# Moving stages by a few places in the five engine orders of a two-layer attention and expert kernel, around GpSimd's key copies

## The edit

Only the orders are edited; each stage keeps its code, its work and its waits. VectorE: the mix weights (W_mix) move from ahead of R0.0 to ahead of R1.1, W_gate to after R0.1, F_ln.4 from the first statistics to ahead of R0.0. GpSimd: F_r.1 moves ahead of K0.0, A0 and A1 ahead of K3.1, A2 and A3 ahead of K0.2. SyncE: the load of four square weights (W_sq) comes second instead of tenth, the contexts of groups 1 and 2 earlier, the bias and gate weights later. TensorE and ScalarE: W_sq comes right after W_qkv, and the zero matmuls are 14 stages with 36 matmuls where there were 6 with 21. Behind group 2 all five orders differ by a few places up to the end (E, N, Z, J, C, D stages by up to ten or so). The heads of the five orders:

```diff
--- before.py
+++ after.py
@@ -69,86 +69,87 @@
 PE_ORDER = """
-    F_ctx.0 W_qkv.0 Z2.0 F_k.0 Z3.0 F_v.0 Z8.0 F_T.0 W_sq.0 F_q.0 Z3.0 S0.0 F_ctx.1 Z2.0 F_k.1 Z3.0 F_ctx.2 S1.0
-    T0.0 F_k.2 T1.0 V0.0 F_T.1 V1.0 F_q.1 T2.0 S0.1 T3.0 O0.0 F_T.2 Y0.0 F_q.2 V2.0 V3.0 T0.1 S1.1 O1.0 F_v.1
-    Y1.0 T1.1 W_small.0 V0.1 F_ctx.3 V1.1 S0.2 O0.1 T2.1 F_k.3 Y0.1 T3.1 W0.0 V2.1 V3.1 W1.0 T0.2 O1.1 S1.2 Y1.1
-    F_v.2 B_T.0 T1.2 B_gate.0 W2.0 V0.2 F_ctx.4 V1.2 T2.2 W3.0 O0.2 F_k.4 Y0.2 T3.2 W4.0 V2.2 V3.2 F_T.3 W5.0
...
+    F_ctx.0 Z5.0 W_qkv.0 W_sq.0 Z2.0 F_k.0 Z3.0 F_v.0 Z7.0 F_T.0 Z2.0 F_q.0 Z2.0 F_ctx.1 S0.0 F_k.1 Z3.0 F_ctx.2
+    Z2.0 F_k.2 S1.0 F_T.1 T0.0 F_q.1 T1.0 V0.0 Z1.0 V1.0 S0.1 F_T.2 O0.0 T2.0 Y0.0 F_q.2 T3.0 V2.0 Z1.0 V3.0 T0.1
+    F_v.1 O1.0 S1.1 T1.1 Y1.0 Z2.0 V0.1 V1.1 F_ctx.3 Z1.0 S0.2 Z4.0 W_small.0 O0.1 T2.1 F_k.3 Y0.1 T3.1 W0.0 V2.1
+    V3.1 Z1.0 T0.2 W1.0 O1.1 S1.2 Y1.1 F_v.2 B_T.0 T1.2 B_gate.0 W2.0 W3.0 V0.2 F_ctx.4 V1.2 T2.2 O0.2 F_k.4 Y0.2
...
 """.split()
 ACT_ORDER = """
-    F_ctx.0 W_qkv.0 F_k.0 F_n.0 F_v.0 F_T.0 F_q.0 F_n.1 F_ctx.1 F_k.1 S0.0 W_sq.0 F_ctx.2 S1.0 T0.0 F_k.2 T1.0 F_T.1
-    S2.0 F_q.1 S3.0 T2.0 F_n.2 O0.0 F_T.2 T3.0 S0.1 F_q.2 T0.1 S1.1 O1.0 F_v.1 T1.1 W_small.0 S2.1 S3.1 F_ctx.3 O0.1
-    T2.1 T3.1 F_k.3 S0.2 W0.0 S1.2 O1.1 W1.0 B_n.0 T0.2 B_T.0 F_v.2 T1.2 S2.2 F_ctx.4 W2.0 S3.2 T2.2 O0.2 W3.0 F_k.4
...
+    F_ctx.0 W_qkv.0 W_sq.0 F_k.0 F_n.0 F_v.0 F_T.0 F_q.0 F_ctx.1 F_k.1 F_ctx.2 S0.0 F_n.1 F_k.2 S1.0 F_T.1 T0.0
+    F_n.2 T1.0 F_q.1 S2.0 S3.0 O0.0 F_T.2 T2.0 T3.0 S0.1 F_q.2 T0.1 S1.1 O1.0 F_v.1 T1.1 S2.1 S3.1 F_ctx.3 O0.1
+    W_small.0 T2.1 T3.1 W0.0 S0.2 F_k.3 S1.2 O1.1 B_n.0 W1.0 T0.2 B_T.0 F_v.2 T1.2 S2.2 S3.2 F_ctx.4 W2.0 T2.2 O0.2
...
 """.split()
 DVE_ORDER = """
-    F_ln.0 F_ln.1 F_ag.0 F_m.0 F_ln.2 F_ln.3 F_ln.4 F_ag.1 F_m.1 M0.0 M1.0 S0.0 S1.0 F_ag.2 M2.0 M3.0 S2.0 S3.0
-    W_mix.0 R0.0 O0.0 M0.1 S0.1 Y0.0 M1.1 S1.1 W_gate.0 R1.0 O1.0 F_ln.5 M2.1 M3.1 Y1.0 S2.1 S3.1 B_ln.0 R0.1 O0.1
-    F_ln.6 F_ln.7 M0.2 S0.2 W_small.0 Y0.1 M1.2 S1.2 B_ag.0 R1.1 O1.1 W0.0 B_m.0 Y1.1 M2.2 W1.0 S2.2 Q0.0 B_ln.1
-    M3.2 Q1.0 S3.2 R0.2 O0.2 F_m.2 W2.0 F_ag.3 B_ag.1 Y0.2 W3.0 R1.2 O1.2 W4.0 Q2.0 W5.0 B_m.1 Y1.2 B_ln.2 B_ag.2
...
+    F_ln.0 F_ag.0 F_m.0 F_ln.1 F_ln.2 F_ag.1 F_ln.3 M0.0 F_m.1 S0.0 M1.0 S1.0 M2.0 M3.0 S2.0 S3.0 F_ln.4 R0.0 O0.0
+    F_ag.2 M0.1 Y0.0 S0.1 M1.1 S1.1 R1.0 F_ln.5 O1.0 F_ln.6 F_ln.7 M2.1 Y1.0 M3.1 S2.1 S3.1 B_ln.0 B_ag.0 R0.1
+    W_gate.0 O0.1 M0.2 M1.2 S0.2 W_small.0 Y0.1 S1.2 W_mix.0 R1.1 O1.1 W0.0 B_m.0 Y1.1 W1.0 M2.2 M3.2 F_m.2 Q0.0
+    S2.2 S3.2 B_ln.1 R0.2 O0.2 W2.0 B_ag.1 Q1.0 Y0.2 F_ag.3 Q2.0 W3.0 R1.2 O1.2 W4.0 W5.0 B_m.1 Y1.2 B_ln.2 B_ag.2
...
 """.split()
 POOL_ORDER = """
-    W_const.0 F_r.0 K0.0 A_x.0 K1.0 F_r.1 K2.0 K3.0 A_x.1 K0.1 K1.1 K2.1 K3.1 K0.2 A0.0 A1.0 A2.0 A3.0 A4.0 K1.2
-    A5.0 A6.0 A7.0 K2.2 K3.2 B_r.0 A_x.2 F_r.2 K0.3 A_x.3 K1.3 K2.3 K3.3 A_x.4 F_r.3 B_r.1 K0.4 K1.4 B_r.2 A_x.5
-    A_x.6 K2.4 K3.4 K0.5 K1.5 K2.5 K3.5 I0.0 I1.0 I2.0 I3.0 I0.1 I1.1 I2.1 I3.1 I0.2 I1.2 K0.6 K1.6 I2.2 I3.2 K2.6
...
+    W_const.0 F_r.0 F_r.1 K0.0 K1.0 A_x.0 A_x.1 K2.0 K3.0 K0.1 K1.1 K2.1 A0.0 A1.0 K3.1 A2.0 A3.0 K0.2 K1.2 K2.2
+    A4.0 A5.0 A6.0 F_r.2 A7.0 K3.2 B_r.0 K0.3 K1.3 A_x.2 K2.3 K3.3 A_x.3 A_x.4 A_x.5 B_r.1 F_r.3 K0.4 A_x.6 B_r.2
+    K1.4 K2.4 K3.4 K0.5 K1.5 K2.5 K3.5 I0.0 I1.0 I2.0 I3.0 I0.1 I1.1 I2.1 I3.1 I0.2 I1.2 K0.6 K1.6 K2.6 I2.2 I3.2
...
 """.split()
 SP_ORDER = """
-    F_ctx.0 W_bo.0 W_gate.0 F_x.0 F_ctx.1 F_x.1 F_x.2 F_x.3 F_x.4 W_sq.0 F_x.5 F_ctx.2 F_ctx.3 F_ctx.4 W_w1.0 F_x.6
-    F_x.7 W0.0 F_ctx.5 F_ctx.6 W1.0 F_ctx.7 L0.0 L1.0 L2.0 P0.0 L3.0 L4.0 P1.0 P2.0 P3.0 P4.0 P5.0 P6.0 P7.0 P8.0
...
+    F_ctx.0 W_sq.0 F_ctx.1 F_x.0 F_ctx.2 F_x.1 F_x.2 F_x.3 W_bo.0 F_x.4 F_ctx.3 F_ctx.4 W_gate.0 W_w1.0 F_ctx.5
+    F_ctx.6 F_x.5 F_x.6 W0.0 F_x.7 F_ctx.7 W1.0 L0.0 L1.0 L2.0 P0.0 P1.0 P2.0 P3.0 L3.0 P4.0 P5.0 P6.0 P7.0 P8.0
...
 """.split()
```

More of the change, by code:

```diff
@@ L71 @@
 PE_ORDER = """
-    F_ctx.0 W_qkv.0 Z2.0 F_k.0 Z3.0 F_v.0 Z8.0 F_T.0 W_sq.0 F_q.0 Z3.0 S0.0 F_ctx.1 Z2.0 F_k.1 Z3.0 F_ctx.2 S1.0
-    T0.0 F_k.2 T1.0 V0.0 F_T.1 V1.0 F_q.1 T2.0 S0.1 T3.0 O0.0 F_T.2 Y0.0 F_q.2 V2.0 V3.0 T0.1 S1.1 O1.0 F_v.1
-    Y1.0 T1.1 W_small.0 V0.1 F_ctx.3 V1.1 S0.2 O0.1 T2.1 F_k.3 Y0.1 T3.1 W0.0 V2.1 V3.1 W1.0 T0.2 O1.1 S1.2 Y1.1
-    F_v.2 B_T.0 T1.2 B_gate.0 W2.0 V0.2 F_ctx.4 V1.2 T2.2 W3.0 O0.2 F_k.4 Y0.2 T3.2 W4.0 V2.2 V3.2 F_T.3 W5.0
-    O1.2 F_q.3 W6.0 Y1.2 F_v.3 S0.3 B_T.1 W7.0 F_ctx.5 B_gate.1 B_T.2 F_k.5 B_gate.2 S1.3 F_T.4 T0.3 F_q.4
@@ new lines @@
+    F_v.1 O1.0 S1.1 T1.1 Y1.0 Z2.0 V0.1 V1.1 F_ctx.3 Z1.0 S0.2 Z4.0 W_small.0 O0.1 T2.1 F_k.3 Y0.1 T3.1 W0.0 V2.1
+    V3.1 Z1.0 T0.2 W1.0 O1.1 S1.2 Y1.1 F_v.2 B_T.0 T1.2 B_gate.0 W2.0 W3.0 V0.2 F_ctx.4 V1.2 T2.2 O0.2 F_k.4 Y0.2
+    T3.2 W4.0 V2.2 V3.2 F_T.3 W5.0 O1.2 F_q.3 W6.0 Y1.2 F_v.3 S0.3 W7.0 B_T.1 F_ctx.5 B_gate.1 B_T.2 F_k.5 B_gate.2
+    S1.3 F_T.4 T0.3 T1.3 F_q.4 B_pos.0 S0.4 F_T.5 F_q.5 T2.3 V0.3 F_T.6 V1.3 T3.3 S1.4 O0.3 T0.4 Y0.3 F_q.6 V2.3
+    V3.3 F_T.7 T1.4 O1.3 F_v.4 Y1.3 S0.5 V0.4 F_ctx.6 V1.4 T2.4 F_k.6 O0.4 T3.4 Y0.4 S1.5 V2.4 V3.4 F_q.7 T0.5 O1.4
@@ new lines @@
+    F_v.5 T1.5 Y1.4 S0.6 V0.5 V1.5 T2.5 F_ctx.7 O0.5 T3.5 Y0.5 F_k.7 V2.5 V3.5 S1.6 O1.5 T0.6 N0.0 Y1.5 E0.0 B_T.3
+    E1.0 B_gate.3 N1.0 E2.0 B_T.4 E3.0 B_gate.4 S0.7 B_T.5 N2.0 E4.0 B_gate.5 E5.0 T1.6 F_v.6 B_pos.1 E6.0 E7.0 E8.0
+    V0.6 E9.0 N3.0 T2.6 V1.6 E10.0 T3.6 E11.0 O0.6 S1.7 E12.0 Y0.6 E13.0 T0.7 E14.0 V2.6 V3.6 N4.0 E15.0 E16.0 E17.0
+    O1.6 F_v.7 T1.7 Y1.6 E18.0 V0.7 V1.7 T2.7 O0.7 T3.7 Y0.7 V2.7 V3.7 O1.7 Y1.7 B_T.6 B_gate.6 N0.1 G0.0 E0.1 B_T.7
+    E1.1 B_gate.7 H0.0 N1.1 E2.1 G1.0 E3.1 N2.1 H1.0 E4.1 G0.1 E5.1 B_pos.2 H0.1 E6.1 E7.1 E8.1 E9.1 C_T.0 G1.1 N3.1
@@ new lines @@
+    E10.1 E11.1 C_s.0 H1.1 E12.1 E13.1 N4.1 G0.2 E14.1 E15.1 C_p.0 E16.1 C_y.0 E17.1 H0.2 E18.1 C_T.1 G1.2 C_s.1
+    H1.2 C_x4.0 N0.2 E0.2 C_k.0 N1.2 E1.2 C_r.0 E2.2 E3.2 C_v.0 G0.3 E4.2 N2.2 H0.3 C_T.2 E5.2 C_s.2 E6.2 G1.3 E7.2
+    C_p.1 N3.2 H1.3 E8.2 G0.4 C_y.1 E9.2 E10.2 C_p.2 H0.4 E11.2 E12.2 C_y.2 E13.2 G1.4 E14.2 C_T.3 C_x4.1 H1.4 C_k.1
+    G0.5 C_s.3 H0.5 C_r.1 C_T.4 G1.5 C_v.1 H1.5 C_x4.2 C_p.3 C_s.4 C_k.2 C_y.3 C_r.2 G0.6 C_p.4 H0.6 C_y.4 G1.6
+    C_x4.3 H1.6 C_k.3 G0.7 C_T.5 C_v.2 H0.7 C_r.3 C_s.5 G1.7 H1.7 C_x4.4 C_T.6 C_v.3 C_p.5 C_s.6 C_y.5 C_k.4 C_T.7
@@ L91 @@
+    C_p.6 C_s.7 C_y.6 C_r.4 C_x4.5 C_p.7 C_v.4 C_y.7 C_k.5 C_x4.6 C_r.5 C_k.6 C_v.5 C_x4.7 C_r.6 C_k.7 C_v.6 C_r.7
+    C_v.7
 """.split()
 ACT_ORDER = """
-    F_ctx.0 W_qkv.0 F_k.0 F_n.0 F_v.0 F_T.0 F_q.0 F_n.1 F_ctx.1 F_k.1 S0.0 W_sq.0 F_ctx.2 S1.0 T0.0 F_k.2 T1.0 F_T.1
-    S2.0 F_q.1 S3.0 T2.0 F_n.2 O0.0 F_T.2 T3.0 S0.1 F_q.2 T0.1 S1.1 O1.0 F_v.1 T1.1 W_small.0 S2.1 S3.1 F_ctx.3 O0.1
-    T2.1 T3.1 F_k.3 S0.2 W0.0 S1.2 O1.1 W1.0 B_n.0 T0.2 B_T.0 F_v.2 T1.2 S2.2 F_ctx.4 W2.0 S3.2 T2.2 O0.2 W3.0 F_k.4
@@ new lines @@
+    F_n.2 T1.0 F_q.1 S2.0 S3.0 O0.0 F_T.2 T2.0 T3.0 S0.1 F_q.2 T0.1 S1.1 O1.0 F_v.1 T1.1 S2.1 S3.1 F_ctx.3 O0.1
+    W_small.0 T2.1 T3.1 W0.0 S0.2 F_k.3 S1.2 O1.1 B_n.0 W1.0 T0.2 B_T.0 F_v.2 T1.2 S2.2 S3.2 F_ctx.4 W2.0 T2.2 O0.2
+    W3.0 F_k.4 T3.2 F_n.3 W4.0 F_T.3 W5.0 O1.2 F_q.3 W6.0 B_n.1 F_v.3 B_T.1 B_n.2 F_ctx.5 B_T.2 F_n.4 F_k.5 S0.3
+    S1.3 T0.3 F_T.4 F_q.4 S2.3 F_n.5 F_T.5 T1.3 F_q.5 F_n.6 S3.3 T2.3 W7.0 S0.4 B_gate.0 T3.3 F_T.6 O0.3 F_n.7 S1.4
+    F_q.6 T0.4 F_T.7 O1.3 T1.4 F_v.4 S2.4 F_ctx.6 S3.4 T2.4 O0.4 T3.4 F_k.6 S0.5 S1.5 F_q.7 O1.4 T0.5 F_v.5 T1.5
@@ new lines @@
+    S2.5 S3.5 T2.5 F_ctx.7 O0.5 T3.5 F_k.7 S0.6 S1.6 B_n.3 O1.5 N0.0 U0.0 B_T.3 B_n.4 U1.0 N1.0 B_T.4 U2.0 B_n.5
+    U3.0 T0.6 B_T.5 U4.0 U5.0 N2.0 F_v.6 T1.6 U6.0 U7.0 B_gate.1 S2.6 S3.6 U8.0 U9.0 N3.0 T2.6 U10.0 S0.7 O0.6 T3.6
+    U11.0 U12.0 U13.0 S1.7 U14.0 N4.0 U15.0 S2.7 U16.0 U17.0 O1.6 T0.7 F_v.7 T1.7 U18.0 S3.7 T2.7 O0.7 T3.7 O1.7
+    B_n.6 B_T.6 J0.0 N0.1 G0.0 J1.0 B_n.7 B_T.7 U0.1 U1.1 N1.1 J0.1 U2.1 G1.0 U3.1 N2.1 J1.1 U4.1 G0.1 U5.1 U6.1
+    U7.1 B_gate.2 J0.2 C_n.0 U8.1 U9.1 N3.1 C_T.0 G1.1 U10.1 U11.1 U12.1 U13.1 N4.1 C_p.0 U14.1 C_pT.0 U15.1 G0.2
```

58 lines of the change are left out of this document (33 added, 25 removed).

## The computation

```
x = x + xattn0(layernorm(x), ctx)      # 16 heads of 8, softmax over 64 context rows
x = x + ffn0(layernorm(x))             # 8 experts, top 2 of softmax, gated hidden 256
x = x + xattn1(ctx, layernorm(x))      # causal attention, keys = values = ctx @ Wq.T
x = x + ffn1(layernorm(x))             # r * (relu(k)**2 @ Wv.T); xr and xk mix x with the row before
```

## The kernel as it stood

| | before |
|---|---|
| time, median of 3 | 236.52 us |
| profiled execution, its time | 236.73 us |
| its span | 234.7 us |
| busy: TensorE, VectorE, ScalarE, GpSimd | 206.1, 170.7, 157.1, 141.6 us |
| mean granted TensorE clock | 0.964 of full speed |

### One profiled run, no edit

One profiled execution on the slowest core, in us unless ns is written; L12 is line 12 of the kernel. 1 busy time (PEld: TensorE's weight loads), 2 busy tenths in 40 slices (PEclk: granted clock), 3 DMA queues, 4 the chain that ended last, 5 costly groups with the idle time before them and its releaser, 6 DMA issues.

```text
span 234.7 us, 6071 instructions
## 1 busy us (share of the span) xinstructions
PE 206.1 (88%) x1796; PEld 149.0 (64%) x1796; DVE 170.7 (73%) x624; ACT 157.1 (67%) x421; POOL 141.6 (60%) x165
## 2 busy tenths in 40 slices
...
GB/s 140 233 280 306 309 18 1 4 0 3 1 3 22 52 41 70 90 79 112 120 133 158 154 114 92 135 247 168 184 142 202 186 178 89 113 51 24 22 45 48
DMA packets 31631, 25.65 MB, mean 109 GB/s; under 512 B 3016, under 2 KB 29040, under 8 KB 31600
## 3 DMA queue, kind: packets, MB, share of 16 engines
...
## 4 chain that ended last, share of the span: by engine, by line
PE 60%; DVE 16%; issue 10%; DMA 5%; ACT 5%; POOL 2%; DVEq 0%; ACTq 0%; POOLq 0%
PE ps L1188 6%; PE ps L1168 6%; PE ps L1177 4%; DMA gg<-gs_slots,dest 4%; PE ps L1247 4%; PE ps L1249 3%; PE ps L1248 3%; PE ps L1082 3%; PE ps L1230 2%; DVE w_nat L985 2%; PE ps L1314 2%; DVE ssub L816 2%; PE ps L1198 2%; PE ps L1089 2%; PE ps L1074 2%
## 5 line engine op out<-in xcount | busy, mean ns | idle before, releaser
L561 POOL DMA_INDIRECT gg<-gs_slots,dest x32 | 31.1, 972 | 22.1 <-DVE accp L991 10.3
L550 POOL DMA_INDIRECT xs_slots<-xnB,dest x32 | 31.3, 979 | 20.3 <-DVE dest L961 11.4
L539 POOL TENSOR_TENSOR kbd<-kk,headmask 128x512 f32<-128x512 f32 x32 | 40.0, 1276 | 4.6 <-ACT kk L614 3.3
L670 ACT ACTIVATE th<-ps 128x256 f32<-128x256 f32 x53 | 20.1, 382 | 15.5 <-PE ps L1249 13.7
L1247 PE MATMUL ps<-w,xsT 128*128 x53 | 20.8, 392 | 8.6 <-DVE w_nat L985 5.0
L985 DVE SCALAR_TENSOR_TENSOR w_nat<-th,ps 128x256 f32<-128x256 f32 x53 | 21.6, 413 | 5.6 <-ACT th L670 5.1
L810 DVE TENSOR_REDUCE mx<-ps 128x8 f32<-128x512 f32 x32 | 21.5, 682 | 5.1 <-PE ps L1168 5.1
L641 ACT ACTIVATE pT<-ps 128x512 f32<-128x512 f32 x32 | 19.0, 595 | 6.4 <-PE ps L1177 5.3
L1188 PEld LDWEIGHTS ps<-vx,pT 128*64 128x64 f32 x512 | 17.4, 141 | 8.3 <-issue 4.0
L816 DVE TENSOR_TENSOR ssub<-ps,mx 128x512 f32<-128x512 f32 x32 | 21.3, 680 | 0.2
L1177 PE MATMUL ps<-ident,prob 128*128 128x128 f32 x128 | 20.3, 282 | 0.8 <-ACT pT L641 0.7
...
## 6 DMA issues: line engine op xcount, KB each, us to landing
...
xs_slots<-xnB,dest POOLq DMA_INDIRECT x32, 2.3
```

Of the source, the lines that this page charges most:

```text
L539: pool.tensor_tensor(kbd[:, i % 2, n, :, :], spread(kk[:, i, 0, bass.ts(n, SEQ)].unsqueeze(1), 1, HPR), headmask[:, :, :], ALU.mult).then_ ...
L550: pool.indirect_dma_start(xs_dram[c % XREG][:, :], bass.IndirectOffsetOnAxis(ap=dest[:, c, k, u:u + 1], axis=0), xn["B"][:, i % XSBUF, t, ...
L561: pool.indirect_dma_start(gg[:, t % 2, k, :], None, gs_dram[c][:, :], bass.IndirectOffsetOnAxis(ap=dest[:, c, k, u:u + 1], axis=0)).then_i ...
```

## On the chip

The kernel now needs 0.8% more time.

The changed kernel is slower: 240.62 us, the median of 19 runs (237.78 to 245.17), against 237.15 us (235.81 to 240.67) in as many runs of the kernel before. Nine of the 19 runs of the changed kernel were slowed by further falls of TensorE's clock, and the ratios in this text leave such runs out. The ratio is 1.008, with a 95% interval of 1.0047 to 1.0114, so about 1.9 us. I had predicted 233.3 us. The profiled execution took 238.68 us, its span is 236.6 us (234.7 before).

A forecast was written before the change was run, and what follows sets the result against it. TensorE was taken to wait at 20 to 30 us for VectorE's mix weights, then to carry the chain to 61 us. At most 7.6 us gained at the head less some 4.3 us gave about 3.3 us net: 233.3 us, range 230.5 to 236.5.

The forecast's parts named there:

- Mostly into gaps: On TensorE: zero matmuls rise from 21 to 36, mostly where it is idle; their cost is only part of some 4.3 us.
- one lump of 4.3 us: Losses after the head: new waits at O1.1, zero matmuls and reshuffled waits in expert and final stages, some 4.3 us.
- The gain at the head: TensorE, 20 to 40 us: O0.0 up to 4.2 us earlier, clock up to 3.4 us; about 7.6 us at most.
- the forecast of 3.3 us: Whole kernel: net gain of about 3.3 us, giving 233.3 us; chance of faster 0.67.
- the chain from 30 us on passes a gain: From 30 to 61 us the chain runs nearly all on TensorE, so what its start gains is passed on.
- the first key copy came later: GpSimd, head: second statistics' loads go first, so the first key copy starts 1 to 2 us later, within slack.
- The slower case: Mix weights stall O1.1 for 5.3 us, clock falls there, later order loses a microsecond: about 238 us; chance of slower 0.16.

## Review

### Why the prediction was wrong

**The main cause: 15 added zero matmuls.** The change raises their number from 21 to 36. Put alone onto the kernel that differs from the one before only in the place of the mix weights, they took it from 233.64 us (0.9842 of before) to 240.26 us (1.0105). Taken out of the changed head with the later orders of before, they brought 1.0119 down to 0.9893. Taken out of the whole change, they brought 1.008 to 1.0005, so that the loss was gone, although these last two intervals just overlap.

| kernel | time against before | 95% interval |
|---|---|---|
| the mix weights moved, nothing else | 0.9842 | 0.9761 to 0.9924 |
| the same and 15 zero matmuls more | 1.0105 | 1.0067 to 1.0143 |
| changed up to 58 us, 21 zero matmuls | 0.9893 | 0.9774 to 1.0011 |
| the same with 36 | 1.0119 | 1.0078 to 1.0159 |
| changed up to 168 us, 21 zero matmuls | 0.9931 | 0.9863 to 0.9999 |
| changed throughout, 21 zero matmuls | 1.0005 | 0.9953 to 1.0056 |
| the change (36 zero matmuls) | 1.0080 | 1.0047 to 1.0114 |

**"Mostly into gaps" was the step that failed.** The prediction let the zero matmuls run where TensorE was idle and put them, with other waits, into one lump of 4.3 us; in the pair of kernels that differ by them alone they cost 2.6%, about 6.2 us, by themselves. The move of the mix weights closes the one gap at the head: with it alone TensorE is busy 9.39 of the 10 us from 20 to 30 us, instead of 7.68. And only two of the added matmuls start in those 10 us; the others start at 5 to 7 us and 33 to 43 us, and from 30 to 40 us TensorE was busy 9.99 of 10 us before the change. In that pair 13 of the 15 stand in the chain of waits, with 3.29 us together, and the first gather came 3.1 us later, at 131.2 instead of 128.1 us. Not all of these 3.1 us need be matmul time: a VectorE operation on the gate weights also took 1.38 us there instead of 0.35. The chain of before showed such a price already: eight zero matmuls took 1.79 us there, 0.22 us each.

```profile
11.12 1.79 PE ps L1089 x16
```

**A second price was not in the sum at all: code.** 15 zero matmuls are 60 instructions (6,071 to 6,131), and everything behind them in TensorE's stream is loaded that much sooner or later against the work. The trace shows these loads as 16 packets of 16 KB on a queue of kind "instruction". In the same pair, one such packet fell into each of two gathers of the tail, whose data was used 4.1 and 4.4 us after their issue instead of 3.1 and 2.8. That makes 2.7 us. Between the first gather and the first of these two, the kernel with the 15 fell back by another 1.7 us; its granted clock was 0.83 from 150 to 160 us there (1.00 without them), which accounts for about 1.7 us, an estimate. With the 3.1 us above this makes the 7.5 us by which the spans of the two profiled executions differ (238.0 and 230.5); over all runs it is the 6.2 us above. That the loads come with the code's shift, and need no order of stages and no zero matmul, the kernel of before with 60 instructions that only waited showed: its two gathers were 0.9 and 1.4 us later behind their issue, each with one code load in it where there had been none. In all eleven kept traces the first of these two gathers has a code load in it, and takes 4.1 to 4.3 us, exactly when the program is 60 instructions longer; without one it takes 3.1 to 3.3 us. No run separates the matmuls' own time from the code's, since the waiting instructions also held TensorE up at the head. The Trainium skill, in "Advanced Engine Details and Errata", section "ISA Cache", gives 16 KB, 256 instructions, as the cache line of an engine's instruction store; the packets' size agrees.

**In the changed kernel itself** the first gather leads by 0.8 us. The gather with a code load in it, at 192.34 us, is issued 1.3 us behind and lands 2.3 us behind: it took 4.29 us instead of 3.25. For the 2.1 us lost ahead of it, a granted clock of 0.83 from 180 to 190 us (1.00 before) accounts for up to 1.7 us, an estimate; the rest stays open. The clock also fell there with the tail of before behind the same head, and with 21 zero matmuls it stayed at 1.00 under either tail. Why it falls there isn't shown: a kernel with 21 zero matmuls had 0.83 elsewhere, from 150 to 160 us.

**The gain at the head was sized too high.** The sum let the transpose of the first attention output on TensorE (O0.0) come up to 4.2 us earlier without the mix weights and added 3.4 us for the clock, 7.6 us. But TensorE had other matmuls until 26.8 us and stood idle for only 2.00 us ahead of that transpose:

```profile
28.80 0.33 PE L1194 MATMUL ps<-ident,onorm 128*128 128x128 f32 x1 [2.00 <-DVE onorm L828]
```

With the mix weights moved and nothing else, it came 2.3 us earlier (26.49 instead of 28.80 us), and the lead with the clock at 1.00 was 4.1 us at the first gather. That this move alone gave 233.64 us, next to the 233.3 us predicted for the whole change, is luck: the forecast of 3.3 us was 7.6 less 4.3 us, and this move alone gained 3.7 us out of a lead of 4.1 us.

**What was right: the mix weights.** They held up O0.0, they were slow because GpSimd was at work beside them on key copies and W1 subtractions, and behind these they shrank, from 1.07 to 1.25 us each to 0.28. The granted clock at the head stayed at 1.00 instead of 0.66. The move alone was worth 3.7 us (233.64 against 237.31) and the lead of 4.1 us lasted from the first gather to the last, so it was right too that the chain from 30 us on passes a gain. Even the first key copy came later, 11.50 instead of 9.99 us, as forecast, and within slack. The Trainium skill, in "SBUF — State Buffer", section "Who interferes with whom", says that a VectorE operation in a two-port mode contends with GpSimd for a port pair that they share, an exclusive lock: whoever issues first has it for the whole instruction, and the other "fully blocks". The trace agrees: an operation on 128 x 2 elements took 1.13 us beside GpSimd and 0.16 us without it.

**The slower case was named for a wrong reason.** It let the mix weights stall the second normalized output of group 1 (O1.1) for 5.3 us; they took 1.1 us.

**The rest of the gain went to the other orders.** Between 0.9842 and 1.0005, whose intervals do not meet, stand steps of about half a per cent, which the intervals don't tell apart one by one. The trace shows two places that may have cost. In the changed kernel VectorE puts two maxima of group 4 between the second and third step of the slots' list; it waits 0.91 us for the first of them, and the list that led by 1.9 us at its selection ends level with before (70.31 and 70.48 us). And in the tail, ScalarE's tanh of an expert stands behind a product on gathered rows, which waited 0.56 us for its gather. Neither was tried by itself.
